# Opening of the attention heads: loads and a store moved behind the barrier, a wait moved, unread products added

## The edit

The loads of the second pair are issued by SyncE at the start of `heads` and not in `project`; behind them comes the store of the last group's rope queries, through a function that `project` returns. TensorE waits for the cleared output bank only after the 15 opening fills. Ten unread products end TensorE's part of `project`, and each opening fill is followed by one unread product (before: none after the first four, one after the next four, two after the others).

```diff
@@ project, SyncE
-                    sp.wait_ge(elo_done, 2 * g + 2)
-                    store("qe", g)
+                    if g < NG - 1:
+                        sp.wait_ge(elo_done, 2 * g + 2)
+                        store("qe", g)
                     p = g - (NG - 1 - pairs.AHEAD)
...
-                    if 0 <= p < pairs.AHEAD:
+                    if p == 0:
                         pairs.load(sp, p)
@@ project, TensorE, at its end
+                for _ in range(UNREAD):          # UNREAD = 10
+                    pe.matmul(psT[0][:, :], consts["ones_b"][:, :], consts["ones_b"][:, :].unsqueeze(1).to_broadcast([P, PER, P]),
+                              start=True, stop=True)
@@ project, returned to attention and passed on to heads
+    def behind(sp):
+        g, j = NG - 1, (NG - 1) % 2
+        at = g % 2 * HALF
+        for part, tile in enumerate((hi, lo)):
+            row = part * DH + DH // 2
+            sp.dma_start(QD[g // 2 * H:(g // 2 + 1) * H, row:row + DH // 2, at:at + HALF], tile["qe"][j].bitcast(F32)
+                         ).then_inc(stored["qe"][j], 16)
@@ heads, SyncE
+                pairs.load(sp, pairs.AHEAD - 1)
+                behind(sp)
                 for tiles in stored.values():
                     for landed in tiles:
                         sp.wait_ge(landed, 32 * (sh.B * T // HALF // 2))
@@ heads, TensorE
-                pe.wait_ge(cleared, 1)
                 for k in range(PER + 1):
                     most(k, 0, 1)
-                    if k >= 4:
-                        unread(2 if k >= 8 else 1)
+                    unread(1)
                 across(0, psS[NS - 1]).then_inc(row_turned, 1)
                 for k in range(PER + 1, L):
                     most(k, 0, 1)
-                    unread(2)
+                    unread(1)
+                pe.wait_ge(cleared, 1)
                 pe.wait_ge(row_done, 1)
```

More of the change, by code:

```diff
@@ L1181, in attention @@
         stored = {k: [ctx.enter_context(nc.semaphore(f"a_stored_{k}{j}")) for j in range(2)] for k in ("ke", "qe", "kc", "qc")}
-        project(nc, sh, X, weight, middle, VP, QD, KD, made, area, early, spare, consts, held, results, pairs, stored)
-        heads(nc, sh, VP, pairs, stored, OD, RD, Y, made, area, wgu, wg_d, wg_in, o_out, spare, consts)
+        behind = project(nc, sh, X, weight, middle, VP, QD, KD, made, area, early, spare, consts, held, results, pairs, stored)
+        heads(nc, sh, VP, pairs, behind, stored, OD, RD, Y, made, area, wgu, wg_d, wg_in, o_out, spare, consts)
 def project(nc, sh, X, weight, middle, VP, QD, KD, made, area, early, spare, consts, held, results, pairs, stored):
@@ L1232, in project @@
             sem(n) for n in ("packed", "p_read", "chi_done", "summed", "ehi_done", "elo_done", "v_made", "v_out"))
+        UNREAD = 10
         FOLDS = [(w, c) for w in (1, 0, 2) for c in range(CC)]
@@ L1621, in _ @@
                         add(g + 4)
+    def behind(sp):
[5 more added lines that the diff above has]
+                         ).then_inc(stored["qe"][j], 16)
+    return behind
 class Order:
@@ L1667, in diagonal, with heads @@
         return [self.place(i, n) for n, (qh, kt) in enumerate(self.STEPS[i]) if kt * P >= qh * HALF]
-def heads(nc, sh, VP, pairs, stored, OD, RD, Y, made, area, wgu, wg_d, wg_in, o_out, spare, consts):
+def heads(nc, sh, VP, pairs, behind, stored, OD, RD, Y, made, area, wgu, wg_d, wg_in, o_out, spare, consts):
     B, T, CC, H, DH = sh.B, sh.T, sh.CC, sh.H, sh.DH
```

## What the kernel has to compute

```python
x = x + 0.5 * ffn(layernorm(x))        # 8 experts, top 2
x = x + attn(layernorm(x))
x = x + 0.5 * ffn(layernorm(x))

# attn: b = 4, h = 16, t = 1024, l = 64, head size 16 (8 plain, 8 with rope)
q_lat, k_lat, v_lat = ((x @ W).reshape(b, t, h, l) for W in (Wq_down, Wk_down, Wv_down))
q = concat(q_lat @ Wq_up_c, rope(q_lat @ Wq_up_e))     # the same for k; v = v_lat @ Wv_up
scores = where(causal, q @ k.T * scale, -inf)
y = softmax(scores) @ v
out = y.reshape(b, t, c) @ Wc
```

## Baseline

| | before |
|---|---|
| time, median of 3 | 1112.97 us |
| the profiled execution, its own time | 1112.92 us |
| its span | 1111.2 us |
| TensorE busy | 925.0 us (83%) |
| VectorE busy | 814.7 us (73%) |
| ScalarE busy | 637.5 us (57%) |
| GpSimd busy | 491.7 us (44%) |
| last projection product ends | 394.3 us |
| first fill of the heads starts | 400.93 us |

### Profiler output for the unedited kernel

The page is one execution under the profiler, slowest core; times in us unless marked ns, Lnnn a source line. Parts: engine busy times, 40 slices in busy tenths (PEclk is TensorE's granted clock), DMA queues, the critical chain, the costliest instruction groups (busy, mean ns, idle before and its releaser), DMA issues. The chain is left out here.

```text
span 1111.2 us, 23111 instructions
## 1 busy us (share of the span) xinstructions
PE 925.0 (83%) x8492; PEld 686.2 (62%) x8492; DVE 814.7 (73%) x1760; ACT 637.5 (57%) x1455; POOL 491.7 (44%) x666
## 2 busy tenths in 40 slices
PE   3026999999569979999999999999994599999930
PEld 1025888888357735665666665666573488888820
DVE  3895555555589856999999999999449655555557
ACT  1662444443468614888888888888958344444400
POOL 2725777775256511223232332323310377777620
PEclk9557999999689965999999999999997599999975
DMA  8824665553648762446555564544249433333258
GB/s 301 301 80 119 201 216 214 197 216 134 204 137 280 208 182 51 89 106 152 110 130 123 128 123 106 127 107 96 69 132 342 145 101 100 105 101 104 96 185 301
DMA packets 101550, 172.81 MB, mean 156 GB/s; under 512 B 17664, under 2 KB 65408, under 8 KB 101440
## 3 DMA queue, kind: packets, MB, share of 16 engines
q1 hardware_dynamic: 87808, 134.09, 41.7%
q0 software_dynamic: 13632, 37.24, 10.3%
HBM read 101.55 MB, written 69.47 MB: 154 GB/s over the span
## 5 line engine op out<-in xcount | busy, mean ns | idle before, releaser
L1952 ACT ACTIVATE spare<-h_psS 128x512 f32<-128x512 f32 x576 | 308.9, 598 | 63.4 <-PE h_psS L1836 55.2
L1980 DVE TENSOR_REDUCE h_part<-h_psM 128x2 f32<-128x1024 f32 (+3 forms) x256 | 253.1, 1020 | 19.0 <-PE h_psM L1811 10.7
L2011 POOL TENSOR_SCALAR_AFFINE_SELECT spare<-spare 128x256 f32<-128x256 f32 x256 | 99.5, 407 | 282.9 <-ACT spare L1952 282.9
L903 PE MATMUL m_psG<-wgu,m_x_hi 128*128 x568 | 192.9, 421 | 1.7 <-DVE m_x_lo L976 1.0
L1836 PE MATMUL h_psS<-h_QT,h_KT 49*128 49x512 f32 x720 | 177.7, 388 | 0.3 <-DMA h_QT<-h_row 0.2
L1867 PE MATMUL h_psO<-spare,a_VP 128*17 128x256 f32 (+3 forms) x3072 | 169.6, 331 | 0.5 <-POOL spare L2011 0.4
L863 POOL DMA_INDIRECT ys<-m_y,m_slot_u x142 | 140.1, 987 | 59.4 <-issue 37.5
L1811 PE MATMUL h_psM<-h_KT,h_QT 48*128 48x128 f32 (+1 forms) x720 | 159.1, 389 | 0.0
L857 POOL DMA_INDIRECT m_xg<-xn,m_slot_u x138 | 133.5, 967 | 47.4 <-issue 38.1
L965 ACT ACTIVATE m_act_g<-m_psG 128x256 f32<-128x256 f32 x142 | 54.8, 386 | 142.0 <-PE m_psG L903 142.0
L1836 PEld LDWEIGHTS h_psS<-h_QT,h_KT 49*128 49x128 f32 x720 | 92.0, 186 | 49.6 <-ACT spare L1952 27.4
(11 more groups left out here) (254 smaller groups left out, 1513.5 us busy)
## 6 DMA issues: line engine op xcount, KB each, us to landing
xn<-spare SPq DMA_DIRECT2D x16, 512.0 KB, 4.2
wg_d<-wgu SPq DMA_DIRECT2D x16, 512.0 KB
results<-ys SPq DMA_DIRECT2D x16, 512.0 KB, 5.8
a_KD<-spare SPq DMA_DIRECT2D x32, 256.0 KB, 3.4
a_OD<-spare SPq DMA_DIRECT2D x128, 64.0 KB, 2.5
wgu<-wg_d SPq DMA_DIRECT2D x16, 512.0 KB, 10.6
last<-ys SPq DMA_DIRECT2D x16, 512.0 KB
h_KT<-a_KD SPq DMA_DIRECT2D x60, 132.0 KB
```

What stands on the lines that cost most here:

```text
L903: m = pe.matmul(out, s[:, c, :], ww[c], start=(n == 0), stop=(n == 3 * CC - 1))
L1952: act.activation(prob[k % NP][:, h, :], psS[x % NS][:, :], ACT.Exp).then_inc(s_read, 1)
L1980: m = dve.tensor_reduce(out, psM[k % NM][:, :, at:at + n], AX.X, ALU.max, negate=True)
L2011: m = pool.affine_select(block, block, [[0, 2], [1, P]], ALU.is_ge, 0.0, 0, -1)
```

## Expected

SyncE's issues ahead of the barrier, then half-clock opening fills, were taken to set the time. Savings of 3.5 + 5.4 + 4.5 = 13.4 us, less about 1 for gaps, gave 1100.5 us, 8 in 10 between 1097.5 and 1108.

## Measured

New time over old: 0.9929, so faster.

The changed kernel takes 1102.88 us (median of 19 runs, 1100.11 to 1112.37) against 1112.97 us before (19 runs beside them). The ratio is 0.9929, 95% interval 0.991 to 0.9948: about 7.9 us less, with 5.8 to 10.0 us within the interval. The two medians lie 10.1 us apart, at the far end of it. Its profiled execution has a span of 1102.7 us against 1111.2, which is 8.5 us less.

The account below looks back on a forecast made before the run.

Parts of the forecast that it names:

- the 13.4 us in its sum: At the opening of the heads: 3.5 us earlier first fill, 5.4 us shorter 18 fills, 4.5 us shorter next pair.
- SyncE holds the barrier, and without it the first fill comes 3.5 us earlier: Turn from projection to heads: with SyncE's eight load issues and last store moved, first fill near 397.4 us, not 400.93.
- With TensorE's pause shrunk, the clock stays full: Turn to the heads: TensorE's pause shrinks from 6.6 to about 1 us, so the clock is expected to stay full.
- The 18 opening fills 5.4 us shorter, the next pair 4.5 us: Opening of the heads at full clock: 18 fills fall from 29.1 to about 23.7 us, next pair from 16.4 to 11.84.
- 18 fills in 23.7 us and the next pair in 11.84, had the clock stayed: Opening fills and next pair, taken at the pace of the later full-clock pairs, 11.84 us per nine fills.
- The moved loads and the moved store cost nothing: In the heads: loads land long before the tenth fill, the store before its row is needed; neither costs time.
- If the clock falls all the same: about 1107 us: Fallback for the opening fills, TensorE partly idle: only some 3.5 us and unread products left out of later fills remain.

Follow-up runs that it names:

- the first experiments: Four on one chip, edits of the changed kernel: SyncE's part alone 1099.17 us; TensorE's part alone 1107.24; old unread numbers 1097.24; two unread products per fill 1094.54.

## Review

### Why the prediction was right and where it failed

The main cause of the gain is that the heads open about 4.1 us earlier: 3.6 us because SyncE no longer issues eight loads and the last store ahead of the barrier between projection and heads (no run moved either by itself), and 0.6 us because TensorE no longer waits there for the cleared output bank. The next largest part is 3.0 us from unread products left out of fills that run at half clock. Leaving them out is no gain by itself, though: with the old numbers of unread products put back into the fills, the changed kernel took 1097.24 us (5 runs), a ratio of 0.9897 whose interval overlaps that of 0.9929, and in its profile the clock was back after 14 us and not after 27. From TensorE's last projection product to its first fill of the heads passed 6.63 us before and 2.47 us after (394.35 to 396.82). With only the loads and the store moved it was 3.06 us; with only TensorE's part of the change (unread products, moved wait) 6.06 us. With only the loads and the store moved the kernel took 1099.17 us, a ratio of 0.9926 (0.9897 to 0.9956) to the kernel before, the same as the whole change's 0.9929, though in its profile a clock that came back earlier makes up the rest of the gain; TensorE's part alone took 1107.24 us, a ratio of 0.9971 (0.9944 to 0.9999).

The prediction of 1100.5 us, within 1097.5 to 1108, held the measured 1102.88, but one of its steps failed. So the nearness of the point is in part luck: 9.9 of the 13.4 us in its sum were to come from a clock that stays full, which it did not, and a larger gain at the turn and unread products left out made up for a part.

- *SyncE holds the barrier, and without it the first fill comes 3.5 us earlier.* Right: 4.11 us by the profiles (400.93 to 396.82), or 4.16 from the last projection product.
- *With TensorE's pause shrunk, the clock stays full.* This is the step that failed. The pause shrank even further than said, to 0.30 us, and the clock was full at the first fill; but it fell about 6 us later, with no wait longer than 0.31 us since, and came back only 27 us after the fall. In these runs what the fills hold decides. With two unread products after each fill and all else as changed, the clock stayed at 2.4 GHz through the opening and the kernel took 1094.54 us; with the ten products ahead of the barrier left out as well, and a pause of 2.38 us, it stayed there in the profile too, though one of those four runs took 1112.55 us at a mean granted clock of 0.901. With one product after each fill it fell in both profiles of the changed kernel, whose runs had medians of 1102.88 and 1103.15 us.
- *The 18 opening fills 5.4 us shorter, the next pair 4.5 us.* Both terms rested on the failed step. Measured were 3.72 us and 1.15 us. Of the 3.72, 2.99 lie in the second nine fills, which run at half clock in both kernels; that is the time of seven unread products that the change leaves out there, 0.43 us each (two took 1.04 us before, one 0.61), and with TensorE's part alone the same stretch was 2.97 us shorter. The other 0.73 us fall in the first nine fills, of which the first six microseconds run at full clock (no run took that term by itself), and the 1.15 us go with a clock that returns earlier in the next pair: 7.7 us into it, where it took 15.25 us, against 10.2 us before, where it took 16.40 (and 12.9 us with TensorE's part alone, where it took 17.63). Sum: 4.11 + 3.72 + 1.15 = 8.98 us by the third pair, of which 8.5 are left in the span.
- *18 fills in 23.7 us and the next pair in 11.84, had the clock stayed.* Too long even then: with two products per fill and a full clock they took 21.80 and 11.77 us.
- *The moved loads and the moved store cost nothing.* Right: the loads were all issued by 400.36 us and the store by 401.57, TensorE was busy without a break from 404 to 430 us, and the copy of the row of maxima at 410.08 us was released by TensorE, not by a store.
- *If the clock falls all the same: about 1107 us.* The fall came, but later than this case assumed: the opening was worth 4.1 and not 3.5 us, the products left out 3.0, and two smaller terms (0.7 and 1.2 us) were not in it.

The Trainium skill, in "TensorE: Matmul & The Clock Gate", section "A second HAM failure mode: psum-queue depth-cycling", tells of a kernel that cycles through PSUM banks and in which TensorE stands idle for moments between groups of products often enough for the clock to go back and forth between its two levels. The trace agrees in part: the fills alternate between two score buffers in PSUM, TensorE waits 0.18 to 0.31 us for VectorE ahead of each of the last four fills before the fall, and the clock falls without any longer pause; but within the opening it falls once and comes back once, and does not go back and forth.

What sets the time at which the clock comes back after a fall stays open. The kernel before and the one with only the loads and the store moved have the same unread products in the fills; in the profile of one the clock was back after 41 us, in that of the other after 14. The changed kernel with the old numbers of unread products in its fills was back after about 14, the changed kernel itself, with one per fill, after 27 in both profiles, and TensorE's part alone, with one per fill too, after 41. The return may also differ between executions of one kernel: of 17 runs of the kernel before beside the first experiments, two took 1102.0 and 1102.3 us at a mean granted clock of 0.913, and the others 1107.8 to 1113.3 us at 0.898 to 0.906; with only the loads and the store moved, six of ten took 1097.1 to 1099.4 us at 0.910 to 0.915 and four 1104.6 to 1107.8 us at 0.903 to 0.907. Each kernel but the changed one was profiled in one execution alone, so a length of 14 or 41 us is that execution's, and that the return makes these groups is not shown. No run told the reasons apart.

### What to carry to other kernels

Ahead of a barrier, look for the queue whose issuing ends last: issues whose data nobody needs at once can go behind it, and here that was worth 3.6 us of opening. Filler products that are to hold TensorE's clock had to stand in the waits of the stage that follows, here two per fill beside a VectorE that was busy throughout, and not only ahead of the barrier; look at the granted clock of the stage for the first microseconds and for the whole of it. Where the clock is down already, the same filler lengthens the work (0.43 us each here), so its number should be set with the clock in view.

### What the hardware showed that was not expected

In the changed kernel the clock fell 6 us into the fills with TensorE never idle there for more than 0.31 us, while in a profile with two unread products per fill a pause of 2.38 us at the barrier did not lower it. Once down, it stayed down for 14 to 41 us, long past the first stretches that the profile shows as busy throughout: in the changed kernel TensorE was busy from 404 us on, and the clock was at half until about 430.
